# GpSimd normalises the first norm's input with two wide operations in place of one operation per tile

### What is the reference?

```python
def _L3_conv_ref(x, norm1_g, norm1_b, qkv_w, qkv_b, rpb_table, proj_w, proj_b, norm2_g, norm2_b, fc1_w, fc1_b, fc2_w, fc2_b):
    ...
    def _layernorm(x, g, b):
        mu = jnp.mean(x, -1, keepdims=True)
        var = jnp.mean(jnp.square(x - mu), -1, keepdims=True)
        return (x - mu) * jax.lax.rsqrt(var + EPS) * g + b
    ...
    shortcut = x
    xn = _layernorm(x, norm1_g, norm1_b)
    xs = jnp.roll(xn, (-ss, -ss), axis=(1, 2))
    ...
    qkv = xw @ qkv_w + qkv_b
    ...
    attn = jax.nn.softmax(scores, axis=-1)
    ...
    x = shortcut + out
    xn2 = _layernorm(x, norm2_g, norm2_b)
    h = jax.nn.gelu(xn2 @ fc1_w + fc1_b, approximate=False)
    x = x + (h @ fc2_w + fc2_b)
    return x
```

### What was edited?

The loop of four operations, each with a tile's own mean and inverse root as scalars per partition, becomes a wide subtraction and a wide multiplication in place. Mean and root are broadcast along the channels. A semaphore orders the second operation behind the first. In the last block the count on that semaphore starts two quads later, as VectorE still does the first two quads; VectorE's own function is untouched.

```diff
-    xn1_done = sem("xn1_done")
+    xn1_done, xn1_centred = sem("xn1_done"), sem("xn1_centred")
...
             pool.wait_ge(rstd_done, j + 1)
             if j > 0:
                 pool.wait_ge(xn1_t_done, j)
-            for t in range(n):
-                last = pool.tensor_scalar(xn1[:, t, :], tokens_of(j)[:, t, :], moments[:, 3, 0, t:t + 1],
-                                          rstd[:, 0, t:t + 1], ALU.subtract, ALU.mult)
-            last.then_inc(xn1_done, 1)
+            mean, root = (a.unsqueeze(2).to_broadcast([TOKENS, n, C]) for a in (moments[:, 3, 0, 0:n], rstd[:, 0, 0:n]))
+            pool.tensor_tensor(xn1[:, 0:n, :], tokens_of(j), mean, ALU.subtract).then_inc(xn1_centred, 1)
+            pool.wait_ge(xn1_centred, j + 1 - (EARLY if from_image else 0))
+            pool.tensor_tensor(xn1[:, 0:n, :], xn1[:, 0:n, :], root, ALU.mult).then_inc(xn1_done, 1)
```

### What did one profiled run look like?

The page is one execution under the profiler, slowest core; times in us unless marked ns, Lnnn a source line. Parts: engine busy times, 40 slices in busy tenths (PEclk is TensorE's granted clock), DMA queues, the critical chain, the costliest instruction groups (busy, mean ns, idle before and its releaser), DMA issues.

```text
span 470.6 us, 15721 instructions; the slowest of 8 cores (468.6 to 470.6 us)
## 1 busy us (share of the span) xinstructions
PE 445.8 (95%) x6459; PEld 315.7 (67%) x6459; DVE 355.3 (75%) x1254; ACT 311.1 (66%) x540; POOL 286.6 (61%) x413
## 2 busy tenths in 40 slices
PE   6789999999999999899999988999999999999996
PEld 4366777676777676554253456888777888877874
DVE  7878777977788976423736999888888888888762
ACT  1367778787768777563352457777777777777771
POOL 5568688855657442145095469777777777766331
PEclk9999999999999999999999999999999999999999
DMA  6414700000000000044061000000000000000000
GB/s 132 144 14 108 163 8 1 3 2 3 1 3 3 1 3 1 2 102 114 10 170 39 1 3 1 16 15 16 14 15 16 14 16 15 16 14 17 14 14 26
DMA packets 15322, 14.93 MB, mean 32 GB/s; under 512 B 10160, under 2 KB 14036, under 8 KB 14932
## 3 DMA queue, kind: packets, MB, share of 16 engines
q1 hardware_dynamic: 11884, 11.08, 9.4%
q0 software_dynamic: 1536, 2.50, 2.1%
q10 hardware_dynamic: 1832, 0.37, 0.5%
HBM read 6.38 MB, written 2.41 MB: 19 GB/s over the span
## 4 chain that ended last, share of the span: by engine, by line
PE 73%; DVE 11%; POOL 5%; SPq 4%; issue 3%; DMA 2%; ACT 2%; POOLq 0%; ACTq 0%; DVEq 0%
PE bank L570 14%; PE bank L580 11%; PE bank L523 7%; PE bank L513 6%; PE bank L426 6%; PE bank L500 5%; PE bank L544 4%; PE bank L488 4%; PE bank L478 4%; SPq L1496 4%; PE bank L471 4%; PE bank L1597 3%; PE bank L535 2%; DMA first_x_all<-x 2%; POOL last_rstd L779 1%
## 5 line engine op out<-in xcount | busy, mean ns | idle before, releaser
L787 POOL TENSOR_TENSOR first_prob<-first_prob,first_row_max 128x512 f32<-128x512 f32 (+1 forms) x39 | 38.6, 992 | 36.6 <-DVE first_row_max L941 36.3
L787 POOL TENSOR_TENSOR last_prob<-last_prob,last_row_max 128x392 f32<-128x392 f32 x48 | 40.6, 850 | 22.3 <-DVE last_row_max L941 22.3
L779 POOL TENSOR_TENSOR last_rstd<-last_moments,minus_half 98x8 f32<-98x8 f32 (+1 forms) x19 | 27.7, 1456 | 36.9 <-DVE last_moments L887 36.9
L779 POOL TENSOR_TENSOR first_rstd<-first_moments,minus_half 128x8 f32<-128x8 f32 (+2 forms) x17 | 22.2, 1308 | 33.8 <-DVE first_moments L887 33.8
L570 PE MATMUL bank<-last_xn_t,last_w 128*128 128x392 f32 x96 | 41.0, 516 | 1.2 <-ACT last_xn_t L680 1.2
L810 POOL TENSOR_SCALAR last_xn<-last_x_all,last_moments,last_rstd 98x96 f32<-98x96 f32 x56 | 39.8, 718 | 1.5
L1706 POOL DMA_DIRECT2D conv_down<-conv_front x48 | 23.8, 504 | 26.6 <-ACT conv_front L1217 26.3
L570 PE MATMUL bank<-first_xn_t,first_w 128*128 128x512 f32 (+1 forms) x78 | 38.7, 586 | 1.1 <-ACT first_xn_t L680 0.7
L580 PE MATMUL bank<-last_w,last_hid_t 128*98 128x96 f32 x384 | 36.9, 253 | 0.0
L580 PEld LDWEIGHTS bank<-last_w,last_hid_t 128*98 128x98 f32 x384 | 34.6, 167 | 1.8 <-issue 0.2
L680 ACT ACTIVATE last_prob_t<-bank 128x392 f32<-128x392 f32 x48 | 22.2, 503 | 19.5 <-PE bank L513 19.5
(11 more groups left out here) (227 smaller groups left out, 1161.3 us busy)
## 6 DMA issues: line engine op xcount, KB each, us to landing
conv_down<-conv_front SPq DMA_DIRECT2D x48, 50.8 KB, 2.4
conv_down<-conv_front POOLq DMA_DIRECT2D x48, 50.8 KB, 2.2
conv_w_hyper<-L_Wh SPq DMA_DIRECT2D x2, 1188.0 KB, 11.3
y<-last_y SPq DMA_DIRECT2D x16, 147.0 KB
first_x_all<-x SPq DMA_DIRECT2D x1, 1392.0 KB, 7.8
first_x_all<-x SPq DMA_DIRECT2D x1, 768.0 KB, 7.8
first_w<-L_w ACTq DMA_DIRECT2D x2, 144.0 KB
last_w<-L_w SPq DMA_DIRECT2D x2, 144.0 KB
```

The source lines that it names most:

```text
L779: last = pool.tensor_tensor(rstd[:, norms, 0:n], moments[:, 5, norms, 0:n], minus_half[0:TOKENS, norms, 0:n], ALU.pow)
L787: pool.tensor_tensor(logits, logits, row_max[:, s, 0:2 * n].unsqueeze(2).to_broadcast([P, 2 * n, N]), ALU.subtract).then_inc(sub_done, 1)
```

### How long did it take before?

| what | us |
|---|---|
| time, median of 3 runs | 473.24 |
| lowest and highest of the 3 | 472.82, 473.93 |
| span of the profiled execution, slowest core | 470.6 |
| spans of all eight cores | 468.6 to 470.6 |
| TensorE busy | 445.8 (95%) |
| VectorE busy | 355.3 (75%) |
| ScalarE busy | 311.1 (66%) |
| GpSimd busy | 286.6 (61%) |

### What did the forecast say?

The prediction took TensorE alone to bound the steady part, so the change gives 0 there; 0 to 0.2 us gained at the start of the last block makes 473.24 - 0.1, or 473.1 us, range 472.3 to 474.0.

### Faster or slower?

Run time went up by 6.7%.

The kernel after takes 505.18 us (median of 4 runs, 503.08 to 505.41) against 473.59 us before (4 runs, 472.82 to 474.07): the ratio is 1.0666, with a 95% interval of 1.0640 to 1.0691. The change costs 31.6 us. The prediction was 473.1 us, 472.3 to 474.0. Medians and ratios leave out one execution, of 509.67 us in the experiment that holds the clears back, in which the four cores of one die ran at a lower clock (0.923 to 0.932) than the others.

The account below looks back on a forecast made before the run.

Parts of the forecast that it names:

- TensorE alone bounded the steady part: Steady part of both Swin blocks: waits go from one matmul group to the next with no gap, GpSimd's normalisation not among them.
- the 1.8 to 2.1 us forecast: GpSimd's two wide operations per quad: 1.7 to 2.0 us together, plus an estimated 0.1 us for the wait between them.
- some 20 were forecast: GpSimd's time over about 26 quads: 0.7 to 1.0 us less per quad, some 20 us in all.
- The sum in the steady part is 0.: Steady part of both Swin blocks: GpSimd's saving lies in front of a slack, so the end moves by 0.
- the slack of GpSimd's own result, 2.5 us: Steady step: GpSimd's normalisation ended at 372.68 us, TensorE first loaded a tile of that quad at 375.18, 2.5 us later.
- wait longer for its next row maxima: Steady part: GpSimd, done sooner with its normalisation, then waits longer for VectorE's row maxima; no gain in the end.
- The way to a slower end that the prediction named: Start of last block: VectorE stretches GpSimd's operations to 1.8 us each, pair 3.7, 0.8 late, 474.1 us; slower had chance 0.09.
- The expected gain at the start of the last block: There TensorE idled 0.82 us for a softmax GpSimd held up; most goes back to waiting for VectorE, leaving 0 to 0.2 us.

### Why was the prediction wrong?

The main cause: GpSimd's two wide operations hold up VectorE's normalisation of the second norm, which runs beside them and which TensorE waits for. Its four operations take 2.05 us instead of 1.06 in the last block, and 5.0 us in the two steps of the first block where GpSimd clears two tiles of the convolution right behind the pair. With the pair made to wait until VectorE is through, and nothing else changed, the kernel took 473.8 us against 473.84 before (ratio 0.9989, 0.9966 to 1.0012).

What the prediction had right: TensorE alone bounded the steady part before. The pair takes 1.81 us with its wait (397.36 to 399.17 us), within the 1.8 to 2.1 us forecast, and GpSimd is busy for 27.9 us less, where some 20 were forecast. TensorE's transpose of the first norm has slack to spare: in the last block it still comes without a wait, 4.8 us after GpSimd is done.

The step that failed is "The sum in the steady part is 0." It was drawn from the slack of GpSimd's own result, 2.5 us, as if a changed operation could reach the end only by its own result. What VectorE did at the same moment was not asked. Its four operations started 0.04 us after GpSimd's and ended 0.11 us before TensorE loaded the first of their results. The slack that counted was that 0.11 us. Of the 0.99 us by which VectorE's four grew, 0.87 us show in each step of the last block (12.83 against 11.96 us), which is 0.99 less the slack.

The size came in two parts. With only the two clears held back until VectorE was through, the kernel took 491.6 us, so the clears behind the pair are worth 13.6 us and the pair by itself 18.0 us. The clears were not changed, but GpSimd got to them 1 us sooner, and one operation of VectorE, held up since the pair, ended only with them. The prediction had a faster GpSimd wait longer for its next row maxima; that it would start the clears beside VectorE was not in it. The traces put the two steps with clears at +14.9 us: 3.60 and 3.42 us of TensorE waiting, and then 6 us at a clock of 0.54 and 10 us at 0.50, which cost about 6 x 0.46 + 10 x 0.50 = 7.8 us more; these add up to 14.8. The first step of the last block pays in the same way: 1.88 us of waiting in place of 0.95, and 6 us at 0.52, add up to 3.8 of its 4.0 us. This fall of the clock came on the slowest core alone.

The way to a slower end that the prediction named, GpSimd's operations stretched by VectorE to 1.8 us each for 474.1 us, saw that the two engines meet and had the direction reversed. GpSimd's operations took 0.83 and 0.91 us beside VectorE, and 0.83 us each when they ran behind it; VectorE's were the ones stretched.

The expected gain at the start of the last block, 0 to 0.2 us, cannot be told from the rest: the kernel after has a 4.0 us longer step there, and with the pair behind VectorE the 95% interval for the whole kernel reaches from 0.34% faster to 0.12% slower than the kernel before.

The Trainium skill's page "SBUF — State Buffer", section "Who interferes with whom", says that VectorE in a mode that uses both of its port pairs and GpSimd contend for one shared pair, and that whichever issues first keeps it for its whole instruction while the other is blocked. The trace agrees for the wide pair in the last block: its first operation began 0.07 us before VectorE's 0.82 us operation and ended 0.06 us before it. With the clears it agrees that VectorE is blocked, but not on who goes first: VectorE's operation of 4.48 us is recorded 0.04 us before GpSimd's second wide one (87.92 against 87.96 us) and was held up all the same. It does not agree for the old form made wide: in the last block one such GpSimd operation of 1.72 us, begun 0.04 us before VectorE's four, held them up by 0.2 us only, so there the measurement decides. Whether VectorE's operations ran in that mode, no run here shows.

### What carries over to other kernels?

Before an operation on GpSimd is made wider or faster, look up in the timeline which VectorE operations run beside it and beside what GpSimd does next, and how much slack those have; the slack of GpSimd's own result is not enough. Work off the critical path can be set behind the operation that it holds up, here by one wait that brought back 31 us. Even so, a faster operation off the path gains nothing by itself: with the collision gone the kernel was as fast as before.

### What did the runs show of the hardware that was not expected?

- Among GpSimd's ways to normalise, it took width and the form with two tensors together to hold VectorE up in the last block. Two operations of two tensors with 384 elements cost VectorE's four operations 0.99 us; the same in operations of 96 elements cost 0.2 us (1.25 us against 1.04 to 1.06); one operation with two scalars over 384 elements cost 0.2 us, though it is 1.72 us long. Four short ones with two scalars, as before the change, cost nothing that shows. Why a wide operation with scalars lets VectorE in was not tried.
- A GpSimd clear holds VectorE up as well, and back to back with the operation in front of it: one VectorE operation, which takes 0.32 us elsewhere, lasted 4.48 us, over the second wide operation and two clears (the steps at 67.17 and 87.92 us of the kernel after).
- The same code can go both ways. With one wide operation with scalars and the clears behind it, two steps on each of the eight cores, VectorE's four took 4.74 us in two of the sixteen and 1.04 us in the other fourteen, though VectorE started 0.82 to 0.83 us after GpSimd in all of them; the slow way made its core 6 to 8 us slower.
- On the slowest core waits of 1.66 to 3.60 us on TensorE were followed by 3 to 10 us at the lower of its two clock levels, so that by a sum like the one above such a wait cost an estimated 1.8 to 2.5 times its length. It need not be so: on the other seven cores a wait of 1.88 to 1.89 us at the start of the last block was followed by a clock of 1.00, and waits of 0.67 us in each step of the last block were followed by no fall either (1.00 from 333 to 346 us).
